# The convolution's block products in a decoder layer: one fp32 matmul, or three fp32r matmuls of high and low parts

## The diff under test

The product within a block, an fp32 matmul, becomes three fp32r matmuls: high by high, high by low, low by high. For them `pairs` is split each step: ScalarE copies it to an fp32r tile (`pairs_hi`) and VectorE subtracts that from it (`pairs_lo`). ScalarE does so at the end of the step in which GpSimd makes the pairs, VectorE at the start of the next. Toeplitz tiles are split likewise once in four heads; they come by two loads in place of one, and the tile to be split has one buffer. The product from the first block to the second stays fp32. Some semaphores are merged, and the tables of the routing's plan lie in another tile.

```diff
-    toeplitz = s.sb("toeplitz", [P, 2, TH, L])
+    toeplitz_raw, toeplitz_next = s.sb("toeplitz_raw", [P, TH, P]), s.sb("toeplitz_next", [P, 2, TH, P])
+    toeplitz_hi, toeplitz_lo = (s.sb(f"toeplitz_{part}", [P, 2, TH, P], F32R) for part in ("hi", "lo"))
+    pairs_hi, pairs_lo = (s.sb(f"pairs_{part}", [P, 2, NT, NI, NI], F32R) for part in ("hi", "lo"))
...
# sync
-                sp.dma_start(toeplitz[:, q % 2], toeplitz_src[:, heads]).then_inc(toeplitz_loaded[q % 2], 16)
+                if q >= 1:
+                    sp.wait_ge(toeplitz_lo_ready, q)
+                sp.dma_start(toeplitz_raw[:], toeplitz_src[:, heads, 0:P]).then_inc(toeplitz_loaded[q % 2], 16)
+                sp.dma_start(toeplitz_next[:, q % 2], toeplitz_src[:, heads, P:L]).then_inc(toeplitz_loaded[q % 2], 16)
...
# tensor
-                    pe.wait_ge(toeplitz_loaded[y // TH % 2], 16 * (y // TH // 2 + 1))
-                pe.wait_ge(pairs_ready, y + 1)
+                    pe.wait_ge(toeplitz_hi_ready, y // TH + 1)
+                    pe.wait_ge(toeplitz_lo_ready, y // TH + 1)
+                pe.wait_ge(pairs_hi_ready, y + 1)
+                pe.wait_ge(pairs_lo_ready, y + 1)
...
-                pe.matmul(y_sum, t[:, 0:P], pairs[:, y % 2], start=True, stop=False, skip_group_check=True)
-                pe.matmul(y_sum[:, half:2 * half], t[:, P:L], pairs[:, y % 2, 0:half], start=False, stop=True,
+                split3(pe, y_sum, (t_hi, t_lo), (pairs_hi[:, y % 2], pairs_lo[:, y % 2]), True, False)
+                pe.matmul(y_sum[:, half:2 * half], toeplitz_next[:, at[0], at[1], :], pairs[:, y % 2, 0:half], start=False, stop=True,
...
# scalar, at the end of step n, behind wo_hi
+            y = n + 1 - LAG
+            if 0 <= y < NIT:
+                act.wait_ge(pairs_ready, y + 1)
+                if y >= 2:
+                    act.wait_ge(y_in_psum, y - 1)
+                act.activation(pairs_hi[:, y % 2], pairs[:, y % 2], ACT.Copy).then_inc(pairs_hi_ready, 1)
+            if n + 2 - LAG >= 0 and (n + 2 - LAG) % TH == 0 and n + 2 - LAG < NIT:
+                q = (n + 2 - LAG) // TH
+                act.wait_ge(toeplitz_loaded[q % 2], 32 * (q // 2 + 1))
+                if q >= 2:
+                    act.wait_ge(y_in_psum, TH * (q - 1))
+                act.activation(toeplitz_hi[:, q % 2], toeplitz_raw[:], ACT.Copy).then_inc(toeplitz_hi_ready, 1)
...
# vector, at the start of step n (y = n - LAG), ahead of oT_lo
+            if 0 <= y < NIT:
+                dve.wait_ge(pairs_hi_ready, y + 1)
+                if y >= 2:
+                    dve.wait_ge(y_in_psum, y - 1)
+                dve.tensor_tensor(pairs_lo[:, y % 2], pairs[:, y % 2], pairs_hi[:, y % 2].bitcast(F32), ALU.subtract)\
+                   .then_inc(pairs_lo_ready, 1)
...
# vector, behind head_out
+            if 0 <= y + 1 < NIT and (y + 1) % TH == 0:
+                q = (y + 1) // TH
+                dve.wait_ge(toeplitz_hi_ready, q + 1)
+                dve.tensor_tensor(toeplitz_lo[:, q % 2], toeplitz_raw[:],
+                                  toeplitz_hi[:, q % 2].bitcast(F32), ALU.subtract).then_inc(toeplitz_lo_ready, 1)
```

More of the change, by code:

```diff
@@ L209, in front_stage @@
     ones_ready, causal_ready, constants = s.sem("ones_ready"), s.sem("causal_ready"), s.sem("constants")
-    same_head_ready, skip_sum_ready = s.sem("same_head_ready"), s.sem("skip_sum_ready")
+    skip_sum_ready = s.sem("skip_sum_ready")
     routerT_in_psum, routerT_ready = s.sem("routerT_in_psum"), s.sem("routerT_ready")
@@ L225, in front_stage @@
         s.sem(n) for n in ("cT_in_psum", "vT_in_psum", "cT_ready", "vT_ready"))
+    toeplitz_hi_ready, toeplitz_lo_ready, pairs_hi_ready, pairs_lo_ready = (
+        s.sem(n) for n in ("toeplitz_hi_ready", "toeplitz_lo_ready", "pairs_hi_ready", "pairs_lo_ready"))
     pairs_ready, y_in_psum, weighted_ready, head_out = (
@@ L231, in front_stage @@
         s.sem(n) for n in ("result_in_psum", "total_ready", "ln2_steps", "std2_ready", "x2_ready"))
-    x2T_in_psum, x2T_ready, logits_in_psum, logits_copied = (
-        s.sem(n) for n in ("x2T_in_psum", "x2T_ready", "logits_in_psum", "logits_copied"))
+    x2T_in_psum, x2T_ready, logits_in_psum = (s.sem(n) for n in ("x2T_in_psum", "x2T_ready", "logits_in_psum"))
     shifted_ready, top_exp_ready, steps, member_ready = (
@@ L631, in tensor @@
                 if y % TH == 0:
-                    pe.wait_ge(toeplitz_loaded[y // TH % 2], 16 * (y // TH // 2 + 1))
-                pe.wait_ge(pairs_ready, y + 1)
+                    pe.wait_ge(toeplitz_hi_ready, y // TH + 1)
+                    pe.wait_ge(toeplitz_lo_ready, y // TH + 1)
+                pe.wait_ge(pairs_hi_ready, y + 1)
+                pe.wait_ge(pairs_lo_ready, y + 1)
                 pe.wait_ge(weighted_ready, y)
-                t, half = toeplitz[:, y // TH % 2, y % TH], NT // 2
-                pe.matmul(y_sum, t[:, 0:P], pairs[:, y % 2], start=True, stop=False, skip_group_check=True)
-                pe.matmul(y_sum[:, half:2 * half], t[:, P:L], pairs[:, y % 2, 0:half], start=False, stop=True,
+                at, half = (y // TH % 2, y % TH), NT // 2
+                t_hi, t_lo = (t[:, at[0], at[1], :] for t in (toeplitz_hi, toeplitz_lo))
+                split3(pe, y_sum, (t_hi, t_lo), (pairs_hi[:, y % 2], pairs_lo[:, y % 2]), True, False)
+                pe.matmul(y_sum[:, half:2 * half], toeplitz_next[:, at[0], at[1], :], pairs[:, y % 2, 0:half], start=False, stop=True,
                           skip_group_check=True).then_inc(y_in_psum, 1)
@@ L806, in gpsimd @@
         pool.affine_select(out=grid, in_=grid, compare_op=ALU.is_ge, fill=0.0, base=NI - 1,
-                           pattern=[[NI, H], [0, NI]], channel_multiplier=-1).then_inc(same_head_ready, 1)
+                           pattern=[[NI, H], [0, NI]], channel_multiplier=-1).then_inc(causal_ready, 1)
         pool.memset(earlier[:], 1.0).then_inc(causal_ready, 1)
-        pool.wait_ge(causal_ready, 4)
+        pool.wait_ge(causal_ready, 5)
         pool.affine_select(out=earlier[:], in_=earlier[:], compare_op=ALU.is_gt, fill=0.0, base=0,
@@ L1034, in choose @@
             dve.wait_ge(logits_in_psum, g + 1)
-            dve.tensor_copy(logits[:].rearrange("p b e -> p (b e)"), ps_misc[:, 0:GB * E]).then_inc(logits_copied, 1)
-            dve.wait_ge(logits_copied, g + 1)
+            step(dve.tensor_copy(logits[:].rearrange("p b e -> p (b e)"), ps_misc[:, 0:GB * E]))
             for b in range(GB):
@@ L1115, in tag_rows @@
             dve.tensor_copy(rows[b][:, :, D:W], tags[:, g * GB + b]).then_inc(rows_ready[b], 1)
-        table, named = (toeplitz[0:1, n].rearrange("p h l -> p (h l)").rearrange("p (j e) -> p j e", j=E) for n in range(2))
+        scratch = v[0:1].rearrange("p a b h d -> p (a b h d)")
+        table, named = (scratch[:, n * E * E:(n + 1) * E * E].rearrange("p (j e) -> p j e", j=E) for n in range(2))
         n_extra = counts_sum[:, E - 1:E]
@@ L1183, in vector @@
         dve.wait_ge(skip_loaded, 16)
-        dve.wait_ge(same_head_ready, 1)
+        dve.wait_ge(causal_ready, 4)
         dve.tensor_scalar(skip_sum[:], same_head[:], skip[:], None, ALU.mult).then_inc(skip_sum_ready, 1)
@@ L1399, in expert_and_combination_stage @@
     choices_in_psum, base_added = s.sem("choices_in_psum"), s.sem("base_added")
-    total_ready, stats_ready, means_ready, std_ready, rstd_ready, shift_ready, normed_ready, stored = (s.sem(n) for n in (
-        "total_ready", "stats_ready", "means_ready", "std_ready", "rstd_ready", "shift_ready", "normed_ready", "stored"))
+    total_ready, norm_steps, means_ready, std_ready, shift_ready, normed_ready, stored = (s.sem(n) for n in (
+        "total_ready", "norm_steps", "means_ready", "std_ready", "shift_ready", "normed_ready", "stored"))
     N_EXTRA, EXPERT, ROW_A, ROW_B, FREED = range(5)
@@ L1786, in vector, with step @@
                 add_to_base(k, c).then_inc(base_added, 1)
+        steps = [0]
+        def step(instruction):
+            steps[0] += 1
+            instruction.then_inc(norm_steps, 1)
+            dve.wait_ge(norm_steps, steps[0])
         def scale_and_shift(c):
             dve.wait_ge(std_ready, c + 1)
-            dve.reciprocal(rstd[:, of_pair(c)], std[:, of_pair(c)]).then_inc(rstd_ready, 1)
-            dve.wait_ge(rstd_ready, c + 1)
+            step(dve.reciprocal(rstd[:, of_pair(c)], std[:, of_pair(c)]))
             dve.scalar_tensor_tensor(out=shift[:, of_pair(c)], in0=agg[:, of_pair(c), 0], scalar=-1.0,
@@ L1804, in vector @@
                 last = dve.bn_stats(stats[:, b, :], base[:, b, :])
-            last.then_inc(stats_ready, 1)
-            dve.wait_ge(stats_ready, c + 1)
+            steps[0] += 1
+            stats_done = steps[0]
+            last.then_inc(norm_steps, 1)
+            dve.wait_ge(norm_steps, stats_done)
             for b in range(2 * c, 2 * c + 2):
@@ L1828, in build @@
         filler, zero_row = s.sb("filler", [P, D + 2]), s.sb("zero_row", [P, D])
```

(8 more changed lines are left out.)

## The computation

```python
x = layernorm(x + attention(x))                 # 16 heads of 128, 16 sequences of 128 tokens
# long convolution, 16 heads of 8 channels, v = x, x1 = x2 = ctx, along the 256 features
kv = vr[:, :, :, None, :] * x2r[:, :, None, :, :]            # pairs of channels
y = irfft(rfft(kv, n=2 * L) * rfft(k, n=2 * L))[..., :L]     # causal convolution with k
y = y + kv * skip
out = einsum('bhijl,bhil->bhjl', y, x1r)
x = layernorm(x + out)
x = layernorm(x + moe(x))                       # 32 experts, 6 a token, and a shared expert
```

## Where the time went without the edit

| | |
|---|---|
| time, median of 3 runs | 1083.19 us (1080.31 to 1086.66) |
| profiled execution: time, span | 1079.45 us, 1077.7 us |
| busy: TensorE, weight load, VectorE, ScalarE, GpSimd | 91%, 85%, 66%, 56%, 53% |
| TensorE busy between 150 and 700 us | 528.80 of 550 us, at the full granted clock |
| `pairs` (L834), GpSimd, 128x256 | x128, 652 ns each |
| a ScalarE copy of 128x256 (L775) | x128, 381 ns each |
| a VectorE subtraction of 128x256 (L1201) | x128, 423 ns each |
| `toeplitz` loads | x32, 512 KB each, 4.7 us to landing |

### One profiled run, no edit

How to read it: one execution, slowest core, us unless ns; L and a number is a source line. 1 busy time by engine, 2 the same in 40 slices (tenths; PEclk the granted TensorE clock), 3 DMA queues, 4 the chain that set the end, 5 groups by cost and what they waited for, 6 DMA issues and landing times.

```text
span 1077.7 us, 22125 instructions
## 1 busy us (share of the span) xinstructions
PE 985.3 (91%) x7234; PEld 916.5 (85%) x7234; DVE 707.7 (66%) x1919; ACT 607.3 (56%) x1529; POOL 571.2 (53%) x694
## 2 busy tenths in 40 slices
PE   5999999999999999999999998777999999999735
PEld 4889999999989999999999997666799999999612
DVE  3544344546746856756856856776688888888655
ACT  3555645555554554554654554213289999999603
POOL 2233444444565566565566557554457777777500
PEclk9999999999999999999999999999999999999968
DMA  5769565565465532223223227235356676676692
GB/s 167 220 198 237 176 185 156 160 184 166 152 195 192 180 113 96 65 71 121 65 65 118 65 65 253 91 104 174 122 178 204 209 209 204 210 213 182 205 351 85
DMA packets 160546, 172.72 MB, mean 160 GB/s; under 512 B 13894, under 2 KB 147885, under 8 KB 160305
## 3 DMA queue, kind: packets, MB, share of 16 engines
q1 hardware_dynamic: 149680, 146.00, 45.7%
q0 software_dynamic: 10752, 25.29, 6.3%
HBM read 100.42 MB, written 77.11 MB: 165 GB/s over the span
## 4 chain that ended last, share of the span: by engine, by line
issue 31%; PE 28%; POOL 27%; DMA 5%; DVE 5%; ACT 2%; SPq 1%; POOLq 0%; ACTq 0%; DVEq 0%
POOL fr_wo_lo L859 8%; POOL fr_pairs L834 6%; POOL queues L842 6%; POOL fr_probs L850 5%; PE ex_ps_gate L1527 3%; PE ex_ps_gate L1531 3%; PE ex_ps_gate L1526 3%; PE ex_ps_rowsT L1515 2%; DMA ex_slot<-results 2%; DMA fr_wo_raw<-in_L_attn_w_out_dram 2%; PE ex_ps_up L1526 1%; PE ex_ps_out L1563 1%; PE ex_ps_out L1568 1%; PE ex_ps_up L1527 1%; PE ex_ps_out L1569 1%
## 5 line engine op out<-in xcount | busy, mean ns | idle before, releaser
L850 POOL TENSOR_TENSOR fr_probs<-fr_probs,fr_causal 128x256 f32<-128x256 f32 x128 | 100.5, 785 | 316.6 <-ACT fr_probs L788 316.6
L784 ACT ACTIVATE fr_capped<-fr_ps_s 128x256 f32<-128x256 f32 x128 | 49.3, 385 | 219.0 <-PE fr_ps_s L655 219.0
L1673 POOL DMA_INDIRECT results<-ex_out,ex_number x128 | 136.8, 1069 | 57.4 <-DVE ex_number L1729 35.3
L1201 DVE TENSOR_TENSOR fr_oT_lo<-fr_ps_oT,fr_oT_hi 128x256 fp32r<-128x256 f32 x128 | 54.1, 423 | 126.6 <-ACT fr_oT_hi L778 126.1
L842 POOL DMA_INDIRECT queues<-fr_rows,fr_place_i x96 | 98.0, 1021 | 38.2 <-DVE fr_rows L1115 20.2
L859 POOL TENSOR_TENSOR fr_wo_lo<-fr_wo_raw,fr_wo_hi 128x256 fp32r<-128x256 f32 x128 | 93.5, 730 | 4.2 <-ACT fr_wo_hi L793 4.2
L834 POOL TENSOR_TENSOR fr_pairs<-fr_vT,fr_cT 128x256 f32<-128x256 f32 x128 | 83.4, 652 | 19.5 <-PE fr_ps_y L637 17.6
L636 PE MATMUL fr_ps_y<-fr_pairs,fr_toeplitz 128*128 128x256 f32 x256 | 79.6, 392 | 12.5 <-DVE fr_weighted L1213 9.3
L53 PE MATMUL fr_ps_acc<-fr_wo_hi,fr_oT_hi 128*128 128x256 f32 x256 | 82.4, 322 | 2.2 <-DVE fr_oT_lo L1201 1.7
L655 PE MATMUL fr_ps_s<-fr_qT,fr_kT 128*128 128x128 f32 x512 | 79.1, 277 | 4.3 <-ACT fr_qT L775 2.6
L905 DVE COPY fr_v<-fr_ps_qv 128x512 f32<-128x512 f32 x63 | 43.5, 691 | 59.5 <-PE fr_ps_qv L55 59.5
(11 more groups left out here) (287 smaller groups left out, 3401.2 us busy)
## 6 DMA issues: line engine op xcount, KB each, us to landing
queues<-filler SPq DMA_DIRECT2D x48, 516.0 KB, 5.6
ex_rows<-queues SPq DMA_DIRECT2D x64, 258.0 KB, 3.0
fr_wo_raw<-in_L_attn_w_out_dram SPq DMA_DIRECT2D x128, 128.0 KB, 2.1
fr_toeplitz<-padded_kernels SPq DMA_DIRECT2D x32, 512.0 KB, 4.7
results<-zero_row SPq DMA_DIRECT2D x24, 512.0 KB, 4.1
ex_slot<-results SPq DMA_DIRECT2D x4, 2048.0 KB, 17.8
ew_gate_up<-in_L_ffn_w_gate_dram SPq DMA_DIRECT2D x33, 176.0 KB
ew_gate_up<-in_L_ffn_w_up_dram SPq DMA_DIRECT2D x33, 176.0 KB
```

Of the source, the lines that this page charges most:

```text
L850: pool.tensor_tensor(half, half, causal[:].unsqueeze(1).broadcast_to([P, GB, N]), ALU.mult)\
L1673: pool.indirect_dma_start(results, bass.IndirectOffsetOnAxis(ap=number[t.out_slot][:, a:a + 1], axis=0), out[t.out_slot][a][:], None, boun ...
```

## Expected

TensorE's matmuls and the string from scores to pairs bind almost equally. Losses averaging 0.75 us, less 0.25 hidden, leave 0.5: 52 us over about 104 steps, plus about 4 in the last 24, giving 1139 us, range 1108 to 1165.

## Measured

New time over old: 1.145, so slower.

The changed kernel takes 1240.07 us (median of 4 runs, 1236.34 to 1241.77) where the kernel before takes 1081.75 (4 runs): a ratio of 1.145, with a 95% interval of 1.140 to 1.151, or some 158 us more. The profiled execution took 1236.34 us, with a span of 1234.6 us.

A forecast was written before the change was run, and what follows sets the result against it.

The forecast's parts named there:

- the mechanism in the head loop: Head loop: pairs must pass a ScalarE copy and a VectorE subtraction before y, 0.9 us with handoffs.
- the loss of steps with a V piece: Head loop, steps with V matmuls: ScalarE waits for pairs ahead of the next qT, losing some 0.65 us net.
- the part that other work was to hide: Head loop: transposes, gates and routing, in 9 of 16 steps, hide some 0.25 of 0.75 us, leaving 0.5.
- the last 24 steps: The 24 steps behind those with scores, paced by VectorE and handoffs, get longer by about 4 us.
- The gain: y's product on TensorE: three fp32r matmuls save 0.07 us a head, 9 us over 128, if TensorE sets the pace.
- Steps without a V piece: Head loop, steps without V matmuls: y comes later by the hop, so the period goes from about 4.0 to 4.85 us.
- The two times that the forecast weighed: Head loop: pairs end at 404.56, the projection ahead of y at about 404.50, so both strings bind almost equally.
- The strongest way to the other side: Head loop: handoffs overlap or pairs come earlier, only TensorE's 9 us gain remains, 1074 us; chance of faster 0.08.

## Looking back

### Why the prediction was right or wrong

The prediction said slower, 1139 us with a range up to 1165; the kernel takes 1240. The direction and the mechanism in the head loop hold, but three terms of its sum were wrong: the loss of steps with a V piece, the part that other work was to hide, and the last 24 steps. The main cause of the measured outcome is order, not work: ScalarE now waits, in the middle of its program, for pairs that GpSimd makes late in the same step, and everything behind waits too. With the pairs made one step earlier, and the same splits, the steps with scores fell from 6.18 to 5.23 us each (5.12 before the change) and the kernel from 1240 to 1138 us.

- **The gain, 0.07 us a head and 9 us in all: right.** Three fp32r matmuls hold TensorE for 0.35 us where the fp32 one held it for 0.43. With the fp32 product put back among all the waits the kernel took 1248 us, a ratio of 1.156 to the kernel before where the change has 1.145, so 8 to 11 us.
- **Steps without a V piece, 0.85 us longer because y, the convolution's product, waits for two more hops: the size right, the path incomplete.** The 52 such steps went from 4.45 to 5.25 us on average, 0.80 more (the shortest had taken 4.13 us, not the 4.0 of the forecast). The two times that the forecast weighed, pairs ready at 404.56 and the projection done at 404.50, are of a step with a V piece, where y began only at 406.26; that they stand for a step without one was assumed. But with an fp32 product, no low part and no wait of y for the parts, and only ScalarE's copy left in place, the kernel took 1183 us and these steps still 5.03; with the same fp32 product and all waits back they took 5.31. So y's wait makes only about 0.3 us of it; the rest is the copy, which delays those of q and k, and through them the next scores, even where y is not late.
- **Steps with a V piece, 0.65 us net because the copy of q comes late: the mechanism right, the size half of what was measured.** The 52 such steps went from 5.79 to 7.10 us, 1.31 more. The forecast let q's copy wait for the pairs alone. But ScalarE has other work in some steps, and it now stands behind the blocked copy too, ahead of q's. In each group of 16 steps two have a square root with a table load of 1.28 us there; these steps, both with a V piece, lost 3.2 and 2.1 us, and all others 0.8 on average. In one of them the wait of TensorE for q's copy went from 0.74 to 2.56 us. Before the change ScalarE had begun this work while TensorE was busy with the projections.
- **"Transposes, gates and routing hide some 0.25 of it, which leaves 0.5": the step that failed first.** The mean loss is 1.06 us (5.12 to 6.18), which is the mean of the 0.80 and the 1.31, and 110 us over 104 steps where 52 were forecast. On the whole nothing was hidden; only two places of 16 lost under 0.1 us. This term, for which the prediction gave no row, makes 26 of the missing 58 us, and the steps with a V piece 34; those without one had been forecast some 3 us too high.
- **The last 24 steps, "paced by VectorE and handoffs, get longer by about 4 us": wrong, 47 us.** Their length went from 70 to 117 us. There the shared expert stands between the convolution's steps, and TensorE used to run y of the next step as soon as VectorE had weighted the last. Now the low part of the pairs comes in VectorE's order behind whatever that step holds. Of the 24 low parts, 9 start right behind the shared expert's hidden product, which waits for SiLU on ScalarE and so for the expert's own matmuls; 3 start behind the sum of the expert's output, which waits for matmuls too; all but one of the others start behind routing, normalization or residual sums. With both parts taken ahead of all that, a step earlier, these steps fell from 120 to 78 us and the kernel from 1138 to 1098 us. With ScalarE's copy kept, but an fp32 product that does not wait for the parts, they took 74. The prediction did not ask what the new waits stand behind in these steps. TensorE's longest wait ahead of y in them (us in total, times, longest), before and after:

```profile
PE fr_ps_y L636 <- DVE fr_weighted L1213: 9.3, 7, 2.5
```

```profile
PE fr_ps_y L53 <- DVE fr_pairs_lo L1224: 25.1, 11, 4.8
```

  One such string in the changed kernel is short enough to see:

```profile
840.66 1.03 PE L571 MATMUL fr_ps_k<-sh_x2T,sh_up_w 128*128 128x256 f32 x4
...
841.73 0.38 ACT L768 ACTIVATE sh_silu<-fr_ps_qv 128x256 f32<-128x256 f32 x1 [4.52 <-PE fr_ps_k L571]
...
842.14 0.42 DVE L1179 TENSOR_TENSOR sh_hidden<-sh_silu,fr_ps_k 128x256 f32<-128x256 f32 x1 [2.48 <-ACT sh_silu L768]
842.48 0.42 DVE L1224 TENSOR_TENSOR fr_pairs_lo<-fr_pairs,fr_pairs_hi 128x256 fp32r<-128x256 f32 x1
...
843.00 0.35 PE L53 MATMUL fr_ps_y<-fr_pairs_hi,fr_toeplitz_hi 128*128 128x256 f32 x1 [1.31 <-ACT fr_pairs_hi L808]
```

  TensorE ends the expert's matmuls at 841.69, SiLU, product and low part follow one on another, and y begins at 843.00. TensorE was idle for 1.31 us. The profile puts this wait down to a high part, but the one that ends at this time is the next head's; that of this head had been ready since 836.68, and y waited for the low part.
- **The strongest way to the other side, that the handoffs overlap and 1074 us remain: did not happen.** Even with earlier pairs and the better order the kernel took 1098 us, 1.5% more than before. By the traces some 11 us of that lie in the steps with scores (5.12 to 5.23 us each, nearly all of it in those with a V piece) and 8 in the last ones (70 to 78 us); what holds them there was not tested.

The Trainium skill, in "PSUM — Partial Sum Buffer" under "Engine vs sequencer instructions", says that the queues of ScalarE, VectorE and GpSimd are strictly first in, first out. The trace agrees: in a step of the changed kernel the copy of q stood for the pairs although its own data had been there for 1.0 us, and in 1.23 us of idle time ScalarE took nothing ahead of order.

The two losses are told apart by stretches and single edits, and they overlap: a kernel with y's wait alone, and ScalarE's wait taken away, was not run. Of the last steps' 47 us, 30.6 are idle time of TensorE (16.1 to 46.7 us) and 16.6 are its busy time (54.0 to 70.6 us), for a few more matmuls and at a granted clock of 0.78 where it had been 0.98; what the clock alone costs within the 16.6 is not separated.

### What to carry to other kernels

An operation added to an engine that has idle time is not free if its input comes late in the step: the in-order engine stands still, and the cost is all that stands behind it, rare work such as table loads included. Before adding a hop, look at when its input ends, what the host engine must do next, and who waits for that; make the input a step earlier if a buffer allows. Then look at each stage of the loop separately, for at its end the same instruction stands behind other work.

### What the runs showed of the hardware

The granted clock of TensorE fell where its waits grew. In the convolution's last 24 steps it was 0.98 before, at 54.03 us busy of 70, and 0.78 after, at 70.59 of 117; with both parts taken a step earlier and ahead of the other work it was 0.85, at 59.70 of 78. Of the two levels, 2.4 and 1.2 GHz, the lower was thus granted for about four tenths of this stretch of the changed kernel, an estimate from the 0.78. The same y matmul starts 0.22 us ahead of the next at the low level and 0.12 at the high one: compare the steps at 843 us and at 847 us of the changed kernel. The granted clock was 1.00 from 843.0 to 843.6 us and 0.55 from 847 to 848.

```profile
843.19 0.28 PE L54 MATMUL fr_ps_y<-fr_pairs_lo,fr_toeplitz_hi 128*128 128x256 f32 x1
...
843.31 0.28 PE L55 MATMUL fr_ps_y<-fr_pairs_hi,fr_toeplitz_lo 128*128 128x256 f32 x1
...
847.31 0.42 PE L54 MATMUL fr_ps_y<-fr_pairs_lo,fr_toeplitz_hi 128*128 128x256 f32 x1
...
847.53 0.41 PE L55 MATMUL fr_ps_y<-fr_pairs_hi,fr_toeplitz_lo 128*128 128x256 f32 x1
```

A table load on ScalarE took 1.28 us and nothing more: in the changed kernel the copy before it ended at 345.03, it ran from 345.05 to 346.33, and the square root began at 346.34. The Trainium skill, in "ScalarE: Activation LUTs" under "What ACT_TABLE_LOAD costs", gives 1283 ns for the load, which agrees, and some 1380 ns of drain on top, which these rows do not show; the measurement decides here.
